# A grouped convolution and a dense layer with adapters, on one core: VectorE computes the scales of x for image n+2 behind the last low half of y, at the end of a step

## The chip, the core and the metric

The kernel runs on one core of a Trainium2 chip. TensorE (PE) multiplies matrices, VectorE (DVE) and ScalarE (ACT) work elementwise, GpSimd (POOL) is used here for maxima over the partitions, and SyncE (SP) issues the transfers. Each engine takes its instructions in order and waits on semaphores that the others raise. The metric is the device time of one launch in microseconds, median of several runs.

## The reference

There are 32 images of 128 channels by 2048 positions. Each goes through a convolution (9 taps, 4 groups of 32 channels, with a term of a condition and a bias), then through a dense layer 2048 to 2048 over the positions, with a bias and a low-rank adapter that depends on the channel's batch entry, and is added to x:

```python
out = lax.conv_general_dilated(x, weight, window_strides=(1,), padding=[(4, 4)],
                               dimension_numbers=('NCH', 'OIH', 'NCH'), feature_group_count=4)
out = out + ctx[:, :, None] + bias[None, :, None]
...
y = jnp.einsum('bsd,od->bso', x, weight) + bias
lo = jnp.einsum('bsr,bor->bso', jnp.einsum('bsd,brd->bsr', x, A), Bw) * LORA_SCALE
return y + jnp.where(use_lora, lo, jnp.zeros((), dtype=y.dtype))
...
x = x + ffn(cond(x, cond_128, ...), ...)
```

## The kernel before

All operands are float32. To use TensorE's 16-bit products the kernel splits each operand into a scaled high half and a low half in float16, and forms three products (high by high, high by low, low by high). The scale of an operand is a power of two taken from its largest magnitude.

Images are pipelined. In step n TensorE multiplies the dense layer of image n (`out_ps`, two passes of 16 blocks: chunks 0 and 1, then chunks 2 and 3) and puts the four group convolutions of image n+1 (`conv_ps`, line 939) between those blocks, after blocks 7, 15, 20 and 26. Image 0 and the halves of the weights make up a prologue; steps 1 and 30, 31 are written out, and steps 2 to 29 run as a loop whose body holds two steps. The order of the instructions on every engine is written by hand in a function `step` for each engine.

VectorE's part for one group g of image n+1 is: `combine_x` (lines 582 to 584, sums and differences of x in `yy_mem`), `low_x` (line 588, the low half of x, after ScalarE's high half, line 406), `conv_out` (lines 604, 607 and the transpose of line 596, after ScalarE's copy of line 413 from `conv_ps`), and `low_y` (line 615, the low half of y, after ScalarE's high half, line 426). Besides, it adds the finished chunks to the residual (`chunk_out`, line 656), selects the adapter (`select_b`, lines 666 and 668; `select_a`, lines 681 to 687), and prepares the scales of x for image n+2: `x_max` (line 557) reduces |x| to one value for each partition, GpSimd takes the maximum over the partitions (line 386, a drain, then line 388), and `x_scales` waits for it (`dve.wait_ge(amax_ready, arrived)`) and computes seven tiny operations (lines 564 to 571): `scl`, `inv`, `es` and `yb` of image n+2.

Who waits for what at the end of a step:

- TensorE starts the dense layer of image n+1 when `yl_ready` says that the low halves of all four groups of y are there (the last is `low_y(n+1, nxt, 3)`), when the adapter of A is selected, and when chunks 0 and 1 of image n have left `out_ps` (`evac`).
- The scales of image n+2 are first read by `high_x(n+2, par, 0)` on ScalarE and `low_x(n+2, par, 0)` on VectorE. TensorE reads their result in the first convolution of step n+1, behind block 7.

Of the kernel before, what the change touches and what calls it, by code (L numbers as in the profile page):

```python
# [80 lines left out]
def build(nc, xq_d, xr_d, wt_d, g_d, pack_d, la_d, lb_d, starts_d, bscr_d, out_d):  # L81
    from contextlib import ExitStack

    with ExitStack() as ctx:
# [67 lines left out]
        def xcol(par):  # L152
            return XB + 2 * par
# [65 lines left out]
        X1_PMAX, X_PMAX = 5, 9  # L219
# [313 lines left out]
        def _(dve):  # L533
            count = [0, 0]

            def link(ins):
                ins.then_inc(dve_chain, 1)
                count[1] += 1

            def settle():  # L540
                dve.wait_ge(dve_chain, count[0] + count[1])

            def scale_of(c, w):

                link(nc.vector.tensor_scalar(amax[:, c:c + w], amax[:, c:c + w], TINY, None, ALU.max))  # L545
                settle()
                link(nc.vector.tensor_scalar(pw[:, c:c + w], amax[:, c:c + w].bitcast(I32), EXP_MASK, None,
                                             ALU.bitwise_and))
                settle()
                link(nc.vector.tensor_scalar(inv[:, c:c + w], pw[:, c:c + w].bitcast(F32), 2.0 ** -TOP, None,  # L550
                                             ALU.mult))
                return nc.vector.tensor_scalar(scl[:, c:c + w].bitcast(I32), pw[:, c:c + w], -1.0, SCALE_BITS,
                                               ALU.mult, ALU.add)

            def x_max(n, par):
                dve.wait_ge(s_xq, 16 * n + 16)
                nc.vector.tensor_reduce(pmax[:, xcol(par):xcol(par) + 1], xq[:, 0:XROW], AX.X, ALU.max,
                                        apply_absolute_value=True).then_inc(pmax_ready, 1)

            def x_scales(n, par, arrived):  # L560
                c = xcol(par)
                dve.wait_ge(amax_ready, arrived)

                link(nc.vector.scalar_tensor_tensor(amax[:, c + 1:c + 2], amax[:, c:c + 1], cw[:, 0:1],  # L564
                                                    cmax[:, 1, bass.ds(n, 1)], ALU.mult, ALU.add))
                settle()
                link(scale_of(c, 2))
                settle()
                link(nc.vector.scalar_tensor_tensor(es[:, par:par + 1], inv[:, c:c + 1], scl[:, c + 1:c + 2],
                                                    inv[:, GX:GX + 1], ALU.mult, ALU.mult))  # L570
                nc.vector.tensor_scalar(yb[:, par, :], ctxb[:, :, bass.ds(n, 1)].rearrange("p g n -> p (g n)"),
                                        scl[:, c + 1:c + 2], None, ALU.mult).then_inc(sc_ready, 1)

            def combine_x(n, g):

                if not (isinstance(n, int) and n == 2 and g == 0):
                    dve.wait_ge(xl_ready, 4 * (n - 2) + g)
                base = g * XGROUP
                odd, even = xq[:, base + 1:base + 1 + PAIRS], xq[:, base + 1 + PAIRS:base + 1 + 2 * PAIRS]
                moved = xq[:, base:base + 2 * (PAIRS + 2)].rearrange("p (c t) -> p c t", c=2)[:, :, 0:PAIRS]  # L580
                both = xq[:, base + 1:base + 1 + 2 * PAIRS].rearrange("p (c t) -> p c t", c=2)
                nc.vector.tensor_tensor(comb[:, 0:2], moved, both, ALU.subtract)  # L582
                nc.vector.tensor_tensor(comb[:, 2], odd, even, ALU.add)
                nc.vector.tensor_tensor(comb[:, 3], odd, even, ALU.subtract).then_inc(c_ready, 1)  # L584

            def low_x(n, par, g):
                dve.wait_ge(xh_ready, 4 * (n - 2) + g + 1)
                nc.vector.scalar_tensor_tensor(xsp[:, g % 2, 1], comb, scl[:, xcol(par):xcol(par) + 1], xsp[:, g % 2, 0],  # L588
                                               ALU.mult, ALU.subtract).then_inc(xl_ready, 1)
# [61 lines left out]
            def chunk_out(n, par, c):  # L651
                h = c // 2
                dve.wait_ge(out_done, 4 * n + c + 1)
                dve.wait_ge(s_xr[h], 16 * n + 16)
                both = residual(n, h)[:, (c % 2) * CHUNK:(c % 2 + 1) * CHUNK]
                nc.vector.scalar_tensor_tensor(both, out_ps[:, c, :], oinv[:, par, c:c + 1], both, ALU.mult,  # L656
                                               ALU.add).then_inc(evac, 1)
# [185 lines left out]
            def step(n, par, warm=False):  # L843
                nxt = 1 - par
                first = not warm and n == 1
                more = warm or n < N - 1
                ahead = warm or n < N - 2
                if not first:
                    chunk_out(n - 1, nxt, 2)
                    chunk_out(n - 1, nxt, 3)  # L850
                if more:
                    combine_x(n + 1, 1)

                select_b(n, [0] if first else range(ADAPTERS))
                if more:
                    low_x(n + 1, nxt, 1)
                    if first:
                        stack_t(n, par)
                    conv_out(n + 1, nxt, 0)
                    combine_x(n + 1, 2)  # L860
                    if first:
                        select_b(n, [1])
                    low_y(n + 1, nxt, 0, first)
                    low_x(n + 1, nxt, 2)
                    conv_out(n + 1, nxt, 1)
                if not first:
                    stack_t(n, par)
                if more:
                    combine_x(n + 1, 3)
                    if first:  # L870
                        select_b(n, [2])
                    low_y(n + 1, nxt, 1, first)
                    low_x(n + 1, nxt, 3)
                    conv_out(n + 1, nxt, 2)
                    low_y(n + 1, nxt, 2, first)
                    select_a(n + 1)
                if ahead and not first:
                    x_max(n + 2, par)
                    x_scales(n + 2, par, n + X_PMAX)
                if more:  # L880
                    conv_out(n + 1, nxt, 3)
                chunk_out(n, par, 0)
                chunk_out(n, par, 1)
                if more:
                    low_y(n + 1, nxt, 3, first)
                if first:
                    x_max(n + 2, par)
                    x_scales(n + 2, par, n + X_PMAX)
                if ahead:
                    combine_x(n + 2, 0)  # L890
                    low_x(n + 2, par, 0)

# [8 lines left out]
            for n in range(LOOP1, N):  # L901
                step(n, n % 2)
# [198 lines left out]
```

## Time and profile before

| | |
|---|---|
| median of 3 runs | 1837.05 us (1834.79 to 1837.49) |
| the profiled execution, span from first to last instruction | 1820.9 us |
| TensorE busy | 1637.9 us, 90% |
| VectorE busy | 1197.6 us, 66% |
| ScalarE busy | 373.1 us, 20% |
| GpSimd busy | 43.3 us, 2% |
| DMA, mean over the span | 67 GB/s |
| mean granted clock of TensorE | 0.959 of full speed |

In a list by time, a row gives start, length, engine, line, operation, output and input; a row with "x2" merges two instructions, and square brackets hold the idle time ahead of it and who ended it. Matmuls overlap: a pair of 512 columns shows 0.59 us, while pairs follow each other every 0.43 us.

### The profile page before, as it was taken

How to read it: one execution, taken by the hardware profiler on the slowest of the kernel's cores; microseconds unless marked ns; L12 is line 12 of the kernel's file. 1: busy time of each engine (PE TensorE's matmuls, PEld its weight loads, DVE VectorE, ACT ScalarE, POOL GpSimd, SP SyncE). 2: the span in 40 equal slices, each digit the busy share in tenths (PEclk: the TensorE clock that was granted, in tenths of full speed). 3: DMA queues.
4: the chain of work that ended last, by engine and by line, in shares of the span. 5: the costliest groups of instructions: out<-in, count | busy, mean ns of one | idle time of the engine just before them, and what ended most of it. 6: DMA issues, size and time to landing. Idle time of an engine off the chain costs nothing.

```text
span 1820.9 us, 23406 instructions
## 1 busy us (share of the span) xinstructions
PE 1637.9 (90%) x8808; PEld 819.6 (45%) x8808; DVE 1197.6 (66%) x2101; ACT 373.1 (20%) x480; POOL 43.3 (2%) x86
## 2 busy tenths in 40 slices
PE   8598988888988888988889988889888889888899
PEld 5244444444544444544444444445444445444454
DVE  5698776766676766666766766656767666667661
ACT  3462221211221211211121211111212112111110
POOL 1211000000000000000000000000000000000000
PEclk9799999999999999999999999999999999999999
DMA  5911111110111110111111111111111101111111
GB/s 228 292 48 70 47 70 47 69 66 36 59 69 46 69 67 36 58 69 46 69 58 35 69 46 69 69 36 56 69 46 69 61 33 67 63 53 69 49 38 52
DMA packets 28101, 121.56 MB, mean 67 GB/s; under 512 B 3632, under 2 KB 5936, under 8 KB 22960
## 3 DMA queue, kind: packets, MB, share of 16 engines
q1 hardware_dynamic: 27504, 120.12, 18.5%
q10 hardware_dynamic: 576, 1.16, 0.2%
q8 instruction: 13, 0.21, 0.0%
q14 instruction: 8, 0.07, 0.0%
HBM read 87.11 MB, written 34.16 MB: 67 GB/s over the span
## 4 chain that ended last, share of the span: by engine, by line
issue 86%; PE 5%; DVE 4%; POOL 1%; ACT 1%; DMA 1%; POOLq 1%; DVEq 0%; ACTq 0%
PE out_ps L959 2%; PE out_ps L965 2%; PE out_ps L961 2%; DVE wst L640 1%; DMA bst<-in_lb 1%; ACT wst L458 1%; POOL amax L388 1%; DVE bsel L668 1%; POOLq L387 0%; DVE amax L545 0%; PE conv_ps L939 0%; DVE xsp L588 0%; DVE yy_mem L596 0%; DVE yy_mem L604 0%; DVE yy_mem L607 0%
## 5 line engine op out<-in xcount | busy, mean ns | idle before, releaser
L959 PE MATMUL out_ps<-wst,yt_mem 128*128 128x512 f16 x1984 | 609.3, 389 | 137.4 <-DVE yt_mem L615 135.8
L961 PE MATMUL out_ps<-wst,yt_mem 128*128 128x512 f16 x1984 | 606.8, 388 | 0.0
L965 PE MATMUL out_ps<-wst,yt_mem 128*128 128x512 f16 x1984 | 602.5, 386 | 0.0
L961 PEld LDWEIGHTS out_ps<-wst,yt_mem 128*128 128x128 f16 x1984 | 197.1, 99 | 250.4 <-issue 26.9
L959 PEld LDWEIGHTS out_ps<-wst,yt_mem 128*128 128x128 f16 x1984 | 160.8, 98 | 303.7 <-DVE wst L656 144.0
L604 DVE SCALAR_TENSOR_TENSOR yy_mem<-yy_mem,yb 128x256 f32<-128x256 f32 x240 | 105.5, 481 | 214.1 <-ACT yy_mem L413 214.1
L965 PEld LDWEIGHTS out_ps<-wst,yt_mem 128*128 128x128 f16 x1984 | 160.4, 98 | 181.4 <-issue 10.3
L588 DVE SCALAR_TENSOR_TENSOR xsp<-yy_mem,scl,xsp 128x1024 f16<-128x1024 f32 x120 | 154.0, 1283 | 74.2 <-ACT xsp L406 74.2
L406 ACT ACTIVATE xsp<-yy_mem,scl 128x1024 f16<-128x1024 f32 x120 | 137.8, 1149 | 296.1 <-DVE yy_mem L584 296.1
L413 ACT ACTIVATE yy_mem<-conv_ps,es 128x512 f32<-128x512 f32 x120 | 82.4, 687 | 527.2 <-PE conv_ps L939 525.9
L939 PE MATMUL conv_ps<-xsp,g_sp 128*128 128x256 f16 x1440 | 177.1, 273 | 10.1 <-DVE xsp L588 6.1
L426 ACT ACTIVATE yt_mem<-yy_mem 128x512 f16<-128x512 f32 x124 | 78.1, 630 | 505.3 <-DVE yy_mem L596 505.3
L939 PEld LDWEIGHTS conv_ps<-xsp,g_sp 128*128 128x128 f16 x1440 | 136.2, 98 | 46.5 <-issue 9.2
L668 DVE SCALAR_TENSOR_TENSOR bsel<-bst,b_mask,bsel 128x2048 bf16<-128x2048 bf16 x64 | 150.5, 2351 | 9.0 <-DVE bsel L666 4.5
L564 DVE SCALAR_TENSOR_TENSOR amax<-amax,cw,cmax 128x1 f32<-128x1 f32 x31 | 6.8, 219 | 207.2 <-POOL amax L388 198.6
L656 DVE SCALAR_TENSOR_TENSOR wst<-out_ps,oinv,wst 128x512 f32<-128x512 f32 x124 | 86.1, 736 | 20.9 <-PE out_ps L994 20.9
L607 DVE SCALAR_TENSOR_TENSOR yy_mem<-conv_ps,es,yy_mem 128x512 f32<-128x512 f32 x120 | 90.1, 751 | 4.3
L615 DVE TENSOR_TENSOR yt_mem<-yy_mem,yt_mem 128x512 f16<-128x512 f32 x116 | 79.6, 687 | 20.2 <-ACT yt_mem L426 20.2
L596 DVE STREAM_TRANSPOSE yy_mem<-yy_mem 128x512 f32<-128x512 f32 x124 | 88.2, 711 | 4.1
L952 PE MATMUL t_ps<-asel,yt_mem 128*128 128x32 f16 x496 | 90.7, 183 | 0.0
L954 PE MATMUL t_ps<-asel,yt_mem 128*128 128x16 f16 x496 | 86.4, 174 | 0.0
L582 DVE TENSOR_TENSOR yy_mem<-xq 128x512 f32<-128x512 f32 x120 | 81.2, 677 | 0.0
(96 smaller groups left out, 857.2 us busy)
## 6 DMA issues: line engine op xcount, KB each, us to landing
xq<-in_xq SPq DMA_DIRECT2D x32, 1026.5 KB, 4.9
wst<-in_xr SPq DMA_DIRECT2D x62, 512.0 KB, 3.7
out<-wst SPq DMA_DIRECT2D x62, 512.0 KB, 2.6
wst<-in_wt SPq DMA_DIRECT2D x8, 2048.0 KB, 15.8
bst<-b_parts_scratch SPq DMA_DIRECT2D x18, 64.0 KB, 8.9
yy_mem<-in_xr SPq DMA_DIRECT2D x2, 512.0 KB, 4.4
out<-yy_mem SPq DMA_DIRECT2D x2, 512.0 KB, 2.6
xsp<-in_g SPq DMA_DIRECT2D x1, 768.0 KB, 5.4
```

Of the source, the lines that this page charges most:

```text
L406: nc.scalar.activation(xsp[:, g % 2, 0], comb, ACT.Identity, scale=scl[:, xcol(par):xcol(par) + 1]).then_inc(xh_ready, 1)
L588: nc.vector.scalar_tensor_tensor(xsp[:, g % 2, 1], comb, scl[:, xcol(par):xcol(par) + 1], xsp[:, g % 2, 0], ALU.mult, ALU.subtract).then_i ...
L596: nc.vector.transpose(transposed(n, g), conv_buf(n, g).rearrange("p (k c) -> p k c", c=GC)).then_inc(yt_ready, 1)
L604: link(nc.vector.scalar_tensor_tensor(ys[:, i * PAIRS:(i + 1) * PAIRS], yt32[:, 0:PAIRS], b, yt32[:, PAIRS:J], ALU.add, op))
L607: link(nc.vector.scalar_tensor_tensor(ys, conv_ps[:, 0, :], es[:, par:par + 1], ys, ALU.mult, ALU.add))
L668: ins = nc.vector.scalar_tensor_tensor(bsel[:], bst3[:, a, :], m, bsel[:], ALU.mult, ALU.add)
L939: last = nc.tensor.matmul(conv_ps[:, c // 2, (c % 2) * PAIRS:(c % 2 + 1) * PAIRS], g_sp[:, gp, c, g, :], xsp[:, g % 2, xp, c, :], start=(i ...
L952: return nc.tensor.matmul(t_ps[:, 0:2 * RANK], yh, asel[:, k].rearrange("p s r -> p (s r)"), start=(k == 0), stop=False)
L954: return nc.tensor.matmul(t_ps[:, 0:RANK], yl, asel[:, k, 0, :], start=False, stop=(k == KT - 1))
L959: nc.tensor.matmul(out_ps[:, c, :], yh, w_part(c, k, 0), start=(k == 0), stop=False)
L961: nc.tensor.matmul(out_ps[:, c, :], yh, w_part(c, k, 1), start=False, stop=False)
L965: nc.tensor.matmul(out_ps[:, c, :], yl, w_part(c, k, 0), start=False, stop=False)
```

## The change

In steps 2 to 29 `x_scales(n + 2, ...)` stood right behind `x_max(n + 2, par)`, ahead of `conv_out(n + 1, nxt, 3)`. It now stands behind `low_y(n + 1, nxt, 3)` and ahead of `combine_x(n + 2, 0)`. `x_max` stays where it was. Step 1, which had both at the end already, keeps its order; steps 30 and 31 have neither. No instruction is added or removed, and TensorE's, ScalarE's, GpSimd's and SyncE's orders are the same.

```diff
@@ -876,7 +876,6 @@
                     select_a(n + 1)
                 if ahead and not first:
                     x_max(n + 2, par)
-                    x_scales(n + 2, par, n + X_PMAX)
                 if more:
                     conv_out(n + 1, nxt, 3)
                 chunk_out(n, par, 0)
@@ -885,8 +884,8 @@
                     low_y(n + 1, nxt, 3, first)
                 if first:
                     x_max(n + 2, par)
+                if ahead:
                     x_scales(n + 2, par, n + X_PMAX)
-                if ahead:
                     combine_x(n + 2, 0)
                     low_x(n + 2, par, 0)
```

VectorE at the end of the loop's second step, before: the maximum of x (L557), then the first of the scales' operations (L564 waits for GpSimd).

```order
L556 ISA
L557 TENSOR_REDUCE pmax<-xq 128x1
L562 REGISTER_ALU
L564 ISA
L564 SCALAR_TENSOR_TENSOR amax<-amax,cw,cmax 128x1
L541 REGISTER_ALU
L545 TENSOR_SCALAR amax<-amax 128x2
L541 REGISTER_ALU
L547 TENSOR_SCALAR pw<-amax 128x2
```

The same place after: behind the maximum stand the last group's output of the convolution (L604, L607), its transpose (L596), two chunks of the output (L656) and the low half of y (L615).

```order
L556 ISA
L557 TENSOR_REDUCE pmax<-xq 128x1
L601 REGISTER_ALU
L604 SCALAR_TENSOR_TENSOR yy_mem<-yy_mem,yb 128x256 x2
L541 REGISTER_ALU
L607 SCALAR_TENSOR_TENSOR yy_mem<-conv_ps,es,yy_mem 128x512
L541 REGISTER_ALU
L596 STREAM_TRANSPOSE yy_mem<-yy_mem 128x512
L654 ISA
L656 SCALAR_TENSOR_TENSOR wst<-out_ps,oinv,wst 128x512 x2
L615 TENSOR_TENSOR yt_mem<-yy_mem,yt_mem 128x16x32
L562 REGISTER_ALU
```

The wait for GpSimd (with L564) has moved from ahead of L604 to behind L615.

VectorE between the low half of y and the first group of image n+2 (L582 to L588), before:

```order
L654 ISA
L656 SCALAR_TENSOR_TENSOR wst<-out_ps,oinv,wst 128x512 x2
L615 TENSOR_TENSOR yt_mem<-yy_mem,yt_mem 128x16x32
L582 TENSOR_TENSOR yy_mem<-xq 128x512
L583 TENSOR_TENSOR yy_mem<-xq 128x256
L584 TENSOR_TENSOR yy_mem<-xq 128x256
L588 SCALAR_TENSOR_TENSOR xsp<-yy_mem,scl,xsp 128x1024
```

And after, where the last of the scales' operations stand ahead of that group:

```order
L552 TENSOR_SCALAR scl<-pw 128x2
L541 REGISTER_ALU
L569 SCALAR_TENSOR_TENSOR es<-inv,scl 128x1
L571 ISA
L571 TENSOR_SCALAR yb<-ctxb,scl 128x4
L582 TENSOR_TENSOR yy_mem<-xq 128x512
L583 TENSOR_TENSOR yy_mem<-xq 128x256
L584 TENSOR_TENSOR yy_mem<-xq 128x256
L588 SCALAR_TENSOR_TENSOR xsp<-yy_mem,scl,xsp 128x1024
```

Everything from L564 to L571 now stands between L615 and L582.

## Rows read from the trace of the kernel before

**Rows 1.** The page's first line: the span.

```profile
span 1820.9 us, 23406 instructions
```

**Rows 2.** All waits: engine, line, waited for: us in total, times, longest.

```profile
PE out_ps L959 <- DVE yt_mem L615: 135.8, 28, 5.1
```

**Rows 3.** In order of time, TensorE, 820 to 900 us: one step.

```profile
832.54 0.59 PE L994 MATMUL out_ps<-bsel,tt 128*128 128x512 bf16 x2
837.88 1.03 PE L959 MATMUL out_ps<-wst,yt_mem 128*128 128x512 f16 x2 [4.75 <-DVE yt_mem L615]
...
842.23 0.59 PE L965 MATMUL out_ps<-wst,yt_mem 128*128 128x512 f16 x2
...
850.76 1.47 PE L939 MATMUL conv_ps<-xsp,g_sp 128*128 128x256 f16 x12
...
887.96 0.59 PE L994 MATMUL out_ps<-bsel,tt 128*128 128x512 bf16 x2
```

**Rows 4.** In order of time, VectorE, 820 to 880 us.

```profile
823.19 2.29 DVE L557 TENSOR_REDUCE pmax<-xq 128x1 f32<-128x2053 f32 x1
832.25 0.22 DVE L564 SCALAR_TENSOR_TENSOR amax<-amax,cw,cmax 128x1 f32<-128x1 f32 x1 [6.77 <-POOL amax L388]
...
833.45 0.88 DVE L604 SCALAR_TENSOR_TENSOR yy_mem<-yy_mem,yb 128x256 f32<-128x256 f32 x2
...
837.06 0.68 DVE L615 TENSOR_TENSOR yt_mem<-yy_mem,yt_mem 128x512 f16<-128x512 f32 x1
...
838.60 0.42 DVE L584 TENSOR_TENSOR yy_mem<-xq 128x256 f32<-128x256 f32 x1
...
865.13 0.88 DVE L604 SCALAR_TENSOR_TENSOR yy_mem<-yy_mem,yb 128x256 f32<-128x256 f32 x2 [5.90 <-ACT yy_mem L413]
```

**Rows 5.** In order of time, GpSimd and ScalarE, the same stretch.

```profile
831.72 0.38 POOL L388 PARTITION_ALL_REDUCE amax<-xmax  x1 [5.96 <-issue]
...
825.83 0.69 ACT L413 ACTIVATE yy_mem<-conv_ps,es 128x512 f32<-128x512 f32 x1 [4.92 <-PE conv_ps L939]
```

**Rows 6.** TensorE in order of time: first and last of the 28 stalls.

```profile
233.81 1.03 PE L959 MATMUL out_ps<-wst,yt_mem 128*128 128x512 f16 x2 [4.87 <-DVE yt_mem L615]
...
1723.53 1.04 PE L959 MATMUL out_ps<-wst,yt_mem 128*128 128x512 f16 x2 [4.96 <-DVE yt_mem L615]
```

**Rows 7.** In order of time, end of step 30: TensorE, then VectorE.

```profile
1772.82 0.59 PE L994 MATMUL out_ps<-bsel,tt 128*128 128x512 bf16 x2
...
1775.49 0.59 PE L965 MATMUL out_ps<-wst,yt_mem 128*128 128x512 f16 x2
...
1766.84 0.88 DVE L604 SCALAR_TENSOR_TENSOR yy_mem<-yy_mem,yb 128x256 f32<-128x256 f32 x2 [3.50 <-ACT yy_mem L413]
...
1770.46 0.68 DVE L615 TENSOR_TENSOR yt_mem<-yy_mem,yt_mem 128x512 f16<-128x512 f32 x1
```

**Rows 8.** TensorE's granted clock, by stretch: us, busy of each engine, PEclk, DMA.

```profile
838.00:842.00 4.00, 4.00 (x12) 1.43 (x12) 2.69 (x5) 1.15 (x1) 0.00 (x0) 0.50 0.52 186
...
1728.00:1820.00 92.00, 88.58 (x489) 42.93 (x487) 41.09 (x73) 9.27 (x13) 0.00 (x0) 1.00 0.13 49
```

**Rows 9.** In order of time, end of step 1 and into step 2: VectorE, TensorE.

```profile
184.27 0.22 DVE L564 SCALAR_TENSOR_TENSOR amax<-amax,cw,cmax 128x1 f32<-128x1 f32 x1 [7.44 <-POOL amax L388]
...
189.47 0.72 PE L939 MATMUL conv_ps<-xsp,g_sp 128*128 128x256 f16 x5 [3.59 <-DVE xsp L588]
```

**Rows 10.** In order of time, prologue: VectorE and GpSimd at work together.

```profile
45.71 1.28 DVE L640 SCALAR_TENSOR_TENSOR wst<-wst,scl 128x1024 f16<-128x1024 f32 x1
...
47.52 1.66 POOL L367 TENSOR_TENSOR bst<-bst 128x784 bf16<-128x784 f32 x1 [7.53 <-issue]
...
128.48 2.47 DVE L640 SCALAR_TENSOR_TENSOR wst<-wst,scl 128x1024 f16<-128x1024 f32 x2
...
128.66 1.31 POOL L343 PARTITION_ALL_REDUCE amax<-pmax  x1 [6.68 <-DVE pmax L557]
...
152.32 1.38 DVE L584 TENSOR_TENSOR yy_mem<-xq 128x256 f32<-128x256 f32 x1
```

## The prediction, written before the changed kernel ran

> **What bounds the kernel now.** I read the page's busy shares first: TensorE is busy for 90% of the span and VectorE for 66%, so TensorE is the engine to follow, and what counts is what keeps it idle or slow. The list of all waits then names one place: TensorE waits 28 times for VectorE's line 615, 135.8 us in all [rows 2]. That is once a step, so the next view is one step in order of time. TensorE's last pair of a step starts at 832.54 and its first matmul of the next at 837.88, 4.75 us of it idle until VectorE's L615 [rows 3]. The reader is to see why L615 is late. VectorE ends the maximum of x at 823.19 + 2.29 = 825.48, then sits until 832.25 for GpSimd [rows 4], whose reduction ends at 831.72 + 0.38 = 832.10 [rows 5]. Only then come the scales, and L604, L607, the transpose, two chunks and L615 behind them, to 837.06 + 0.68 = 837.74. TensorE starts 0.14 us later. But the data for L604 had been there since ScalarE's L413 ended at 825.83 + 0.69 = 826.52 [rows 5]. So the path that sets the step's end is: maximum, GpSimd, scales, L604 to L615, dense layer. Nothing of image n+1 needs the scales of image n+2.
>
> There is a second cost: after the stall TensorE's pairs take 1.03 us instead of 0.59 [rows 3], and the granted clock is 0.50 from 838 to 842 us, the lower level, 1.2 GHz, against 1.00 in a stretch of 92 us with no such stall ahead [rows 8].
>
> **The change part by part.** The seven operations are the same; they move behind L615. The sum is made for 28 steps (2 to 29) and for what a boundary between two steps costs.
>
> A boundary without a stall is in the trace: at the end of step 30, which has no scales to compute, TensorE goes from the last L994 pair at 1772.82 to the L965 pair of block 1 at 1775.49, 2.67 us [rows 7]. From there to the step's last L994 the full clock gives 887.96 - 842.23 = 45.73 us [rows 3]. A step without stall or slow clock is thus 45.73 + 2.67 = 48.40 us. The 28 stalls begin new steps at 233.81 up to 1723.53, so the mean step is 1489.72 / 27 = 55.18 us [rows 6]. The excess is 6.78 us a step: 4.85 us of idle time as the trace counts it (135.8 / 28), and 1.93 us that are nearly all half clock. In the step shown it is 842.23 - 832.54 - 2.67 = 7.02 us.
>
> Does it all go? VectorE without the scales in between: L604 starts when ScalarE is done, at 826.52 plus about 0.1. From L604's start to L615's end it takes 837.74 - 833.45 = 4.29 us [rows 4], so L615 ends at 830.9. Step 30 confirms this order: L604 at 1766.84, having waited for ScalarE, L615 done at 1771.14, that is 4.30 us, and two chunks among them without waiting for TensorE [rows 7]. TensorE's last pair starts at 832.54 and the next would follow 0.43 us later, at 832.97, so L615 has 2.1 us in hand. In step 30 it was likewise done 1.68 us before the last pair even started. The maximum of x stays ahead of L604 and ends at 825.48, 1.0 us before L604 could start: it is hidden, and if it were late by up to 3.1 us TensorE would still not see it. The stall goes, and with it the reason for the slow clock.
>
> What is late next? The scales now wait behind L615, from 830.9 to the same 832.25, and cost VectorE 833.45 - 832.25 = 1.20 us, then combining, ScalarE's high half and L588. Step 1 shows that whole chain in the new order: from L564 at 184.27 to the convolution it releases at 189.47, 5.20 us [rows 9]. There TensorE did wait 3.59 us, because in step 1 the maximum of x too stands at the end. With the scales at 832.25 the operands are ready at 837.45. TensorE reaches that convolution at 832.54 + 2.67 + (850.76 - 842.23) = 843.74 [rows 3, 7]. Margin 6.3 us. So the moved wait costs nothing. VectorE, after that, is later against TensorE by some tenths to 1 us up to the next convolution's output; it has 5.90 us idle ahead of the second one [rows 4], and that absorbs it. The residual's and output's transfers are issued after the chunks of L656, which come earlier than before, and the load of x follows combine_x of group 3, which keeps its place against TensorE: nothing is added on SyncE, and no DMA of GpSimd is passed.
>
> One cost the loop of before does not show: VectorE and GpSimd now work side by side in the 6.5 us of the reduction, where VectorE sat still. The prologue has both. GpSimd's reduction took 1.31 us instead of 0.38 beside a VectorE operation with two inputs in SBUF, and VectorE kept its pace (2.47 us for two, where one takes 1.28) [rows 10]. The other way round, L584 took 1.38 us beside a GpSimd operation on 512 columns, 0.42 us alone [rows 4]. The idle stretch ahead of a GpSimd instruction (7.53 us before 47.52) did not slow VectorE's L640 inside it, 1.28 us. So the bounds for one collision are 0 and 0.96 us on either engine. GpSimd's reduction is 0.38 us long and starts at 831.72, after L615's end; the tiny copy ahead of it stands right behind the maximum of x, before L604. I take 0; even 0.96 us lies inside the 2.1 and 6.3 us of margin.
>
> The Trainium skill ("SBUF — State Buffer", section "Who interferes with whom") says that a VectorE instruction with two SBUF inputs contends with a GpSimd instruction that reads SBUF, and the one that comes second waits for the whole of the other. The prologue's rows agree in both directions. Read strictly it speaks against the change only if GpSimd's reduction holds the port over its whole 6 us, and that is the second rival below.
>
> Sum: 28 x 6.78 = 189.8 us off. The last two steps, step 1, the prologue and the 3.59 us of step 2 stay. Span 1820.9 - 189.8 = 1631.1 us [rows 1]; the median of the runs lies 16.15 us above the span, so 1647.2 us.
>
> **The rivals.**
>
> *The margin at the boundary is eaten, and a small stall stays.* If all of the two-input operations between L604 and L615 were slowed by 0.96 us (three of them, L604 twice and L615: 2.9 us) TensorE would stall for 0.8 us, and at worst lose the slow-clock 1.9 us as well: 28 x 0.8 = 22 to 28 x 2.7 = 76 us back, 1670 to 1723 us. Against it: GpSimd's reduction of 0.38 us is too short to meet all three.
>
> *GpSimd's reduction locks VectorE out for its whole length.* Then L604 waits until about 832.25 anyway, and all that is won is that the scales' 1.20 us stand behind L615: 28 x 1.20 = 34 us, 1803 us. In every reduction of the loop VectorE was idle, so the loop can't exclude it. Against it: L640 at 45.71 ran at its usual length in such a stretch, and the L343 at 128.66 did not slow VectorE.
>
> *Slower: GpSimd starved.* The same contention, with GpSimd losing: VectorE's work keeps the reduction from finishing, the scales come late by D, and VectorE stands in the wait with `combine_x` and `low_x` of the next image queued behind it. TensorE then stalls at the first convolution by D - 6.3 us. It is slower than before once D is over 6.3 + 4.85 = 11.2 us (the slow clock is paid in both cases), which means a reduction of 18 us instead of 6.6. At D = 13 it is 28 x 1.8 = 50 us more, 1887 us. The prologue's worst is 0.93 us more, so this is remote.
>
> *The change does nothing.* That would need another wait to end last at the same time as L615, such as the chunks in `out_ps`; step 30 shows none. 1837 us.
>
> A clock that falls under a load without pauses would act as a partial case too. The 92 us at 1.00 [rows 8] speak against it, but they are the longest such stretch there is.
>
> **How the numbers follow.** The stated forecast has 0.86, the small stall 0.06, the lock 0.03, no effect 0.02, slower 0.02, a clock that gives part back 0.01. The likeliest gives 1647 us. Its own uncertainty is the 0.1 us in a step's length, 3 us in all, and run-to-run spread of 2 to 3 us. I widen upwards to the lower end of the small stall: 1640 to 1670. A change under about 0.2% can't be told from none by a measurement of this kernel; the chances are 0.96 faster, 0.02 the same, 0.02 slower.
>
> **What would show it right or wrong.** In the profile after: TensorE's wait for L615 is gone from the list of waits; steps in the loop are 48.4 us apart; VectorE's wait for GpSimd is still there once a step, but 1.3 us long in the loop instead of 6.77; L604 of group 3 waits for ScalarE; the granted clock is 1.00 through the loop; the pair of VectorE's L588 and TensorE's first L939 shows no wait except in step 2. It is wrong if L604 still starts behind GpSimd's reduction (lock), if TensorE waits at L959 for L615 or L656 (margin), if it waits at L939 for L588 (late scales), or if steps come out longer than 48.4 us with no wait in them (clock).

## The result, and the profile after

The changed kernel takes 1636.35 us (median of 4 runs, 1636.15 to 1637.21) against 1836.05 us before (4 runs, 1834.79 to 1837.49): a ratio of 0.8917, 95% interval 0.8904 to 0.893. It is faster by 199.7 us, where 190 were forecast, and lies 3.65 us below the stated range of 1640 to 1670. The way it got there is the predicted one. What missed is one term at the end of the sum, from the span to the median, and the experiments below say why.

The page of the profiled execution after (its time was 1636.42 us, its span 1634.6):

```profile
span 1634.6 us, 23420 instructions
PE 1588.6 (97%) x8808; PEld 811.2 (50%) x8808; DVE 1197.5 (73%) x2101; ACT 373.1 (23%) x480; POOL 44.0 (3%) x86
```

The count of instructions in that line differs between executions of one program too (23374 in another one of before). VectorE's busy time is what it was (1197.6 before); the same work now lies in a shorter span. TensorE's fell by 49.3 us although it does the same matmuls, as it spends less time at half clock. In the list of all waits after (engine and line, waited for: us in total, times, longest) the row TensorE to L615 of [rows 2] is not there any more, and VectorE's wait for GpSimd is:

```profile
POOL amax L388 <- issue: 178.9, 29, 7.2
DVE yy_mem L604 <- ACT yy_mem L413: 172.5, 59, 5.3
DVE amax L564 <- POOL amax L388: 51.6, 29, 7.9
```

One step's end after, VectorE, GpSimd, then TensorE, each in order of time, with VectorE's L588 between TensorE's last two rows (compare [rows 3 to 5]; TensorE's lines are numbered one lower after, so L958 is the L959 of before and L938 the L939):

```profile
754.37 2.28 DVE L557 TENSOR_REDUCE pmax<-xq 128x1 f32<-128x2053 f32 x1
757.74 0.88 DVE L604 SCALAR_TENSOR_TENSOR yy_mem<-yy_mem,yb 128x256 f32<-128x256 f32 x2 [1.08 <-ACT yy_mem L413]
...
761.36 0.68 DVE L615 TENSOR_TENSOR yt_mem<-yy_mem,yt_mem 128x512 f16<-128x512 f32 x1
763.69 0.22 DVE L564 SCALAR_TENSOR_TENSOR amax<-amax,cw,cmax 128x1 f32<-128x1 f32 x1 [1.65 <-POOL amax L388]
...
763.17 0.38 POOL L388 PARTITION_ALL_REDUCE amax<-xmax  x1 [6.24 <-issue]
...
763.72 0.59 PE L993 MATMUL out_ps<-bsel,tt 128*128 128x512 bf16 x2
764.15 0.59 PE L958 MATMUL out_ps<-wst,yt_mem 128*128 128x512 f16 x2
...
767.57 1.28 DVE L588 SCALAR_TENSOR_TENSOR xsp<-yy_mem,scl,xsp 128x1024 f16<-128x1024 f32 x1 [1.31 <-ACT xsp L406]
...
774.92 1.47 PE L938 MATMUL conv_ps<-xsp,g_sp 128*128 128x256 f16 x12
```

The reader is to see four things. L604 starts behind ScalarE and not behind GpSimd. L615 is done at 762.04, 2.11 us before TensorE begins the next step at 764.15, which follows its last pair at the usual 0.43 us. And GpSimd is as slow as ever, 6.24 us idle ahead of its reduction; the wait for it is 1.65 us instead of 6.77, because VectorE did other work in the meantime. Last, VectorE's L588, the last operand of TensorE's first convolution, is done at 768.85, 6.07 us before TensorE asks for it at 774.92. The scales' L564 start 28 times in the loop, from 231.20 to 1537.88 us, so the steps are 1306.68 / 27 = 48.40 us apart. The granted clock between 229.5 and 1590 us is 1.00, where it was 0.96 (busy time of TensorE's matmuls, its weight loads, VectorE, ScalarE, GpSimd, then clock, DMA share and GB/s):

```profile
229.50:1590.00 1360.50, 1360.50 (x7786) 691.86 (x7784) 1020.40 (x1824) 283.89 (x364) 15.70 (x55) 1.00 0.18 65
```

The same stretch before:

```profile
229.50:1590.00 1360.50, 1240.27 (x6831) 615.75 (x6832) 900.57 (x1608) 250.33 (x321) 13.60 (x48) 0.96 0.16 57
```

### The profile page after: what moved, and what is told of

Read it like the earlier page. It is cut to its first block, busy times and chain, and to the rows that moved or that the text cites. A ratio compares the mean times of both kernels' runs of the same rounds, so it can differ in the third digit from the quotient of the medians.

```text
span 1634.6 us, 23420 instructions
## 1 busy us (share of the span) xinstructions
PE 1588.6 (97%) x8808; PEld 811.2 (50%) x8808; DVE 1197.5 (73%) x2101; ACT 373.1 (23%) x480; POOL 44.0 (3%) x86
## 4 chain that ended last, share of the span: by engine, by line
PE 88%; DVE 4%; issue 4%; ACT 1%; DMA 1%; POOL 1%; ACTq 0%; DVEq 0%; POOLq 0%
PE out_ps L958 26%; PE out_ps L964 25%; PE out_ps L960 25%; PE conv_ps L938 9%; PE out_ps L993 2%; DVE wst L640 1%; DMA bst<-in_lb 1%; ACT wst L458 1%; DVE bsel L668 1%; PE conv_ps L927 1%; PE t_ps L951 0%; DVE xsp L588 0%; DVE amax L545 0%; PE t_ps L953 0%; DVE yy_mem L584 0%
## 5 line engine op out<-in xcount | busy, mean ns | idle before, releaser
L958 PE MATMUL out_ps<-wst,yt_mem 128*128 128x512 f16 x1984 | 590.4, 379 | 1.6 <-DVE yy_mem L656 1.6
L960 PE MATMUL out_ps<-wst,yt_mem 128*128 128x512 f16 x1984 | 590.7, 379 | 0.0
L964 PE MATMUL out_ps<-wst,yt_mem 128*128 128x512 f16 x1984 | 589.9, 378 | 0.0
L960 PEld LDWEIGHTS out_ps<-wst,yt_mem 128*128 128x128 f16 x1984 | 192.6, 97 | 236.4 <-issue 1.8
L964 PEld LDWEIGHTS out_ps<-wst,yt_mem 128*128 128x128 f16 x1984 | 158.8, 97 | 176.4 <-issue 1.4
L958 PEld LDWEIGHTS out_ps<-wst,yt_mem 128*128 128x128 f16 x1984 | 161.2, 97 | 156.8 <-issue 3.4
L604 DVE SCALAR_TENSOR_TENSOR yy_mem<-yy_mem,yb 128x256 f32<-128x256 f32 x240 | 105.6, 482 | 172.5 <-ACT yy_mem L413 172.5
L588 DVE SCALAR_TENSOR_TENSOR xsp<-yy_mem,scl,xsp 128x1024 f16<-128x1024 f32 x120 | 153.9, 1283 | 74.3 <-ACT xsp L406 74.3
L938 PE MATMUL conv_ps<-xsp,g_sp 128*128 128x256 f16 x1440 | 177.9, 273 | 9.1 <-DVE xsp L588 6.6
L938 PEld LDWEIGHTS conv_ps<-xsp,g_sp 128*128 128x128 f16 x1440 | 136.5, 98 | 45.3 <-issue 7.7
L656 DVE SCALAR_TENSOR_TENSOR wst<-out_ps,oinv,wst 128x512 f32<-128x512 f32 x124 | 86.0, 735 | 22.6 <-PE out_ps L993 22.6
L615 DVE TENSOR_TENSOR yt_mem<-yy_mem,yt_mem 128x512 f16<-128x512 f32 x116 | 79.6, 686 | 20.2 <-ACT yt_mem L426 20.2
L607 DVE SCALAR_TENSOR_TENSOR yy_mem<-conv_ps,es,yy_mem 128x512 f32<-128x512 f32 x120 | 90.1, 751 | 4.3
L596 DVE STREAM_TRANSPOSE yy_mem<-yy_mem 128x512 f32<-128x512 f32 x124 | 88.1, 711 | 4.1
L582 DVE TENSOR_TENSOR yy_mem<-xq 128x512 f32<-128x512 f32 x120 | 81.1, 676 | 0.0
L951 PEld LDWEIGHTS t_ps<-asel,yt_mem 128*128 128x128 f16 x496 | 48.2, 97 | 59.1 <-issue 0.3
```

What stands on the lines that cost most here:

```text
L596: nc.vector.transpose(transposed(n, g), conv_buf(n, g).rearrange("p (k c) -> p k c", c=GC)).then_inc(yt_ready, 1)
L604: link(nc.vector.scalar_tensor_tensor(ys[:, i * PAIRS:(i + 1) * PAIRS], yt32[:, 0:PAIRS], b, yt32[:, PAIRS:J], ALU.add, op))
L607: link(nc.vector.scalar_tensor_tensor(ys, conv_ps[:, 0, :], es[:, par:par + 1], ys, ALU.mult, ALU.add))
L938: last = nc.tensor.matmul(conv_ps[:, c // 2, (c % 2) * PAIRS:(c % 2 + 1) * PAIRS], g_sp[:, gp, c, g, :], xsp[:, g % 2, xp, c, :], start=(i ...
L951: return nc.tensor.matmul(t_ps[:, 0:2 * RANK], yh, asel[:, k].rearrange("p s r -> p (s r)"), start=(k == 0), stop=False)
L958: nc.tensor.matmul(out_ps[:, c, :], yh, w_part(c, k, 0), start=(k == 0), stop=False)
```

## Experiments

Twelve runs were made in three groups, each group on one chip with runs of the kernel before beside it. The kernel before took 1829.3, 1831.9 and 1832.0 us there, against 1836.05 in the first comparison. Where a time is set against the changed kernel's 1636.35 us of the first comparison, some us are thus uncertain, and the distance between steps is the surer measure.

### The kernel before once more: where 16 us went

No edit.

> The kernel before, unchanged, once more. Theory (the lost 14 us): the profiled execution of before was a short one. Its steps ran at half clock for less than those of the timed executions; every other execution of before then has a span of about 1833 to 1836 us, under 2 us below its own time, at a lower mean clock than 0.959 (about 0.950), and its steps in the loop are about 55.6 us apart instead of 55.18, with the same stall of about 4.9 us in each. Rival: some 16 us of every launch of before really lie outside the span (1820.9 against 1837), and the change took them away; then this run's spans are near 1821 with times near 1837.

Measured: 1829.54 us (12 runs, 1823.05 to 1831.91), ratio to the kernel before beside it 0.9999 (0.9987 to 1.0011). Each of these executions lists its span beside its time, and so do the 33 of the kernel before that ran beside the three groups. In all 45 the time is 1.7 to 1.9 us above the span; the spans go from 1821.3 to 1833.1 us. The profiled execution of before, 1820.9 us, lies below every one of them. Its 1837.05 us were the median of other executions, so 1837.05 - 1820.9 = 16.15 us was not "what lies around the span". Its clock points to a short execution of the same kind as the others: at 0.959 it stands next to the two shortest of the 45, with 1821.3 and 1821.8 us at 0.958.

Its page's first line:

```profile
span 1829.8 us, 23374 instructions
```

Its waits:

```profile
PE out_ps L959 <- DVE yt_mem L615: 137.4, 28, 5.1
```

And in order of time, TensorE behind the first and the last stall:

```profile
236.42 1.03 PE L959 MATMUL out_ps<-wst,yt_mem 128*128 128x512 f16 x2 [4.90 <-DVE yt_mem L615]
...
1731.73 1.04 PE L959 MATMUL out_ps<-wst,yt_mem 128*128 128x512 f16 x2 [4.88 <-DVE yt_mem L615]
```

This execution is 8.9 us longer than the one of before, with stalls of nearly the same length (137.4 us in all against 135.8). Its steps are 1495.31 / 27 = 55.38 us apart, 0.20 more than [rows 6] gave, 5.6 us in all; the first stall ends 2.6 us later, and 0.7 us come behind the last. Step by step, the executions repeat a few lengths: about 56.3, 55.5, 55.0 and 54.7 us. Six steps of this execution are longer than 56.1 us, against four of the profiled one of before. The stalls differ by a few tenths; what differs more is how long TensorE stays at half clock behind them (in the profiled execution of before the first pair at full speed starts 2.6 us behind the first pair after the stall up to 617.62, and 6.0 us behind it after the stall up to 781.71). The theory holds in its core: the profiled execution of before was a short one, with less time at half clock, at 0.959 against 0.952. But the 2.6 us ahead of the first stall were not expected, and the other spans (1833 to 1836 us) and the steps (55.6 us) were put too high for this chip.

### TensorE kept at work through its stall

The kernel before, with this ahead of the waits at the start of steps 2 to 30:

```diff
+WARM = 24
...
+                if warm or n == N - 2:
+                    for _ in range(WARM):
+                        nc.tensor.matmul(t_ps[:, 128:512], g_sp[:, 0, 0, 0, :], wst16[:, 0:384], start=True, stop=True)
                 pe.wait_ge(yl_ready, 4 * n)
```

> The kernel before, with 24 matmuls of 384 columns, whose result nobody reads, ahead of TensorE's wait at the start of steps 2 to 30, so that TensorE works through some 3.9 us of its stall. The stall's cause stays. Theory: a stall costs its idle time (about 5.0 us) and then a stretch at half clock; with TensorE at work the clock stays 1.00 and only the second part goes: 1.9 us x 28 = 53 us by the profiled execution of before, 2.4 x 28 = 67 us if the timed executions lose more there: 1770 to 1785 us. Rival: the slow pairs behind the stall do not come from the pause but from something else (weight loads, VectorE's or the transfers' traffic at a step's start): time stays at 1836, or rises where the added matmuls are in the way.

Measured: 1775.62 us, ratio 0.9713 (0.9695 to 0.9732): 53.7 us less than the 1829.27 us beside it. In order of time, TensorE at one boundary:

```profile
764.05 4.06 PE L1003 MATMUL t_ps<-wst,g_sp 128*128 128x384 f16 x24
769.07 0.60 PE L960 MATMUL out_ps<-wst,yt_mem 128*128 128x512 f16 x2 [0.95 <-DVE yt_mem L616]
```

The step still starts when L615 (here L616) is done, but its first pair takes 0.60 us, not 1.03: full clock behind 0.95 us of pause. The steps are (1677.74 - 234.62) / 27 = 53.45 us apart, which is 48.40 for the work and 5.05 for the stall. So a step of before splits into 48.40 us of work, 5.05 us of stall and 1.9 us (53.7 / 28) of half clock, as the prediction had split it, and the time lies in the expected 1770 to 1785 us. The Trainium skill ("TensorE: Matmul & The Clock Gate", section "HAM oscillation — how this bites in real kernels") describes kernels that pay for a pause in each iteration twice, once waiting and once at half clock; these rows agree, with 1.9 us a step for the second part.

### The scales one place earlier

The changed kernel, `x_scales` ahead of the last low half of y:

```diff
                 chunk_out(n, par, 1)
+                if ahead and not first:
+                    x_scales(n + 2, par, n + X_PMAX)
                 if more:
                     low_y(n + 1, nxt, 3, first)
                 if first:
                     x_max(n + 2, par)
+                if first:
+                    x_scales(n + 2, par, n + X_PMAX)
                 if ahead:
-                    x_scales(n + 2, par, n + X_PMAX)
```

> The changed kernel, with the scales in steps 2 to 29 ahead of the last low half of y instead of behind it (behind the two chunks). VectorE then waits for GpSimd to about 0.4 us ahead of TensorE's boundary, computes the scales in 1.20 us and the low half in 0.68. Theory: the cost of a place is what its chain runs over TensorE's boundary: about 1.4 us of stall a step, 28 x 1.4 = 39 us, with the clock staying at 1.00 behind so short a pause: 1675 us. Rival: any pause brings the half clock, 1.9 us more a step: 1729 us. Second rival: the two chunks ahead of the wait already free TensorE and the low half is not what it waits for: 1636 us.

Measured: 1677.18 us, ratio 0.9158 (0.9143 to 0.9173), 40.8 us above the changed kernel. The steps are (1578.42 - 232.03) / 27 = 49.87 us apart, 1.47 more than 48.40, which gives 41 us for 28 steps. VectorE's L564 and L615, and TensorE:

```profile
728.94 0.22 DVE L564 SCALAR_TENSOR_TENSOR amax<-amax,cw,cmax 128x1 f32<-128x1 f32 x1 [2.21 <-POOL amax L388]
...
730.14 0.68 DVE L615 TENSOR_TENSOR yt_mem<-yy_mem,yt_mem 128x512 f16<-128x512 f32 x1
...
730.96 0.60 PE L961 MATMUL out_ps<-wst,yt_mem 128*128 128x512 f16 x2 [1.43 <-DVE yt_mem L615]
```

A stall of 1.1 to 1.6 us a step, and full clock behind it: only the overrun is paid. What TensorE waits for at the boundary is the low half of y, so the place behind it is the first free one.

### The maximum too at the end

The changed kernel, `x_max` directly ahead of `x_scales` in every step:

```diff
-                if ahead and not first:
-                    x_max(n + 2, par)
...
-                if first:
+                if ahead:
                     x_max(n + 2, par)
-                if ahead:
                     x_scales(n + 2, par, n + X_PMAX)
```

> The changed kernel, with the maximum of x too at the end of steps 2 to 29 (the order that step 1 has). The maximum then starts 2.1 us ahead of TensorE's boundary, GpSimd's result is there 9 us later, and the operands of the next convolution 5.2 us behind that, about 12.0 us behind the boundary, where TensorE asks for them at 10.8. Theory: 1.0 to 1.3 us of stall a step at the first convolution (L938), 28 to 36 us, clock 1.00: 1664 to 1673 us; this shows that it matters that the maximum kept its early place. Rival: as step 2 shows, 4 us of stall and the half clock behind it, up to 6 us a step: 1800 us. Second rival: no stall, since VectorE is free earlier: 1636 us.

Measured: 1718.53 us, ratio 0.9392 (0.937 to 0.9415), 82 us above the changed kernel. Steps are (1630.90 - 245.60) / 27 = 51.31 us apart. The place of the stall was right, its size was not:

```profile
747.91 0.19 POOL L386 TENSOR_TENSOR xmax<-pmax,zero 128x1 f32<-128x1 f32 x1 [44.89 <-DVE pmax L557]
754.90 0.38 POOL L388 PARTITION_ALL_REDUCE amax<-xmax  x1 [6.80 <-issue]
...
760.71 1.48 PE L935 MATMUL conv_ps<-xsp,g_sp 128*128 128x256 f16 x12 [2.15 <-DVE xsp L588]
```

TensorE waits 2.1 to 3.2 us at the first convolution (2.5 in the mean) instead of 1.0 to 1.3. Most of the difference is GpSimd: from the copy's start to the reduction's end it takes 7.37 us here and 7.8 in the mean of the loop, where the changed kernel needs 6.7 (6.80 in the step shown above). A step costs 2.9 us more in all. The 0.4 us beyond the wait are in part half clock, which followed in four of the 28 steps, behind waits of 2.3 to 3.0 us. Why GpSimd is slower at this place was not tried. What the run shows is that keeping the maximum at its early place is worth 82 us.

### The maximum of step 1 early too

```diff
-                if ahead and not first:
+                if ahead:
                     x_max(n + 2, par)
...
-                if first:
-                    x_max(n + 2, par)
```

> The changed kernel once more, beside the others on one chip. Theory: 1636 us, span within 2 us of the time, loop steps 48.4 us apart at a clock of 1.00, spread under 2 us since no stall in the loop depends on the clock. Rival (16 us outside the span in before, of which the change left 2): the same time, so this run alone does not part them; it gives the measure for the kernel that moves the maximum in step 1.

> The changed kernel, with the maximum of x for image 3 ahead of the last group's output in step 1 too, as in every other step. In step 1 the scales come so late that TensorE waits 4.06 us at the first convolution of step 2. GpSimd does the low halves of y in this step and ends the last at about 2.3 us before the maximum ends. Theory: GpSimd's work then is the limit and 2.3 us of the 4.06 go: 1634 us, 0.14% less than the changed kernel. Rival: GpSimd's queue holds the reduction (it now stands between no other work, but the low halves run longer beside VectorE's maximum and outputs), or the maximum delays the last group's output by as much: the time stays within 0.5 us of the changed kernel's or is above it.

Measured on one chip: the changed kernel 1635.91 us (ratio 0.8939, 0.8922 to 0.8955), with steps 48.40 us apart as expected, but a spread of 2.7 us (1633.52 to 1636.26) where under 2 was expected. With the early maximum it is 1631.68 us (0.8918, 0.8902 to 0.8934). The span of the profiled execution is 1631.4 us, and TensorE's wait in step 2 is 2.56 us, 1.5 less than 4.06:

```profile
190.85 1.37 PE L936 MATMUL conv_ps<-xsp,g_sp 128*128 128x256 f16 x11 [2.56 <-DVE xsp L588]
```

The direction is as expected, but 1.5 us of the wait go and not 2.3. GpSimd's copy does start 2.24 us earlier (177.17 against 179.41), but 7.88 us pass idle between it and the reduction instead of 7.23. The medians are 4 us apart where 2.3 were expected. The intervals of the two ratios overlap, so the size is not settled.

### How late may the scales be?

Four kernels make GpSimd's result later. The first two put one or two more reductions (each with a drain) ahead of the real one:

```diff
                     nc.gpsimd.drain()
+                    for _ in range(2):
+                        nc.gpsimd.partition_all_reduce(xtra[:], xmax[:], P, RMAX)
+                        nc.gpsimd.drain()
                     nc.gpsimd.partition_all_reduce(amax[:, c:c + 1], xmax[:], P, RMAX).then_inc(amax_ready, 1)
```

> The changed kernel, with one more maximum over the partitions and a drain on GpSimd ahead of the real one in every step (its result is not used), which makes the scales late by D, about 6 us. Theory: the moved wait has 6.1 to 6.3 us in hand before TensorE would notice at the first convolution of the next step, so the time stays at 1636 to 1640 us (D - 6.2, up to 0.3 us a step). Rival (the moved wait is what TensorE will meet next, with VectorE's other work queued behind it): a stall of some us in every step, over 1700 us.

> The changed kernel, with two more maxima over the partitions and drains on GpSimd ahead of the real one, D about 12 us. Theory: TensorE stalls D - 6.2, about 6 us, at the first convolution of each of the 28 steps and then pays about 2 us at half clock: 28 x 8 = 224 us, 1860 us, slower than the kernel before; the point at which the moved wait costs more than it won is D near 11 us. Rival (the margin is larger, because VectorE and TensorE have other slack in the step): under 1700 us.

Measured: 1635.66 us (ratio 0.8931, 0.8916 to 0.8946) and 1637.43 us (0.8941, 0.8926 to 0.8955). The first figure is the expected one for the wrong reason, the second is far off. GpSimd in order of time, with two more:

```profile
754.93 0.19 POOL L387 TENSOR_TENSOR xmax<-pmax,zero 128x1 f32<-128x1 f32 x1 [40.68 <-DVE pmax L561]
761.30 0.38 POOL L390 PARTITION_ALL_REDUCE xtra<-xmax  x1 [6.19 <-issue]
761.86 0.35 POOL L390 PARTITION_ALL_REDUCE xtra<-xmax  x1 [0.17 <-issue]
762.38 0.35 POOL L392 PARTITION_ALL_REDUCE amax<-xmax  x1 [0.17 <-issue]
```

A reduction behind a reduction costs 0.55 us, the drain between them included. The 6 us stand only between the copy and the first of them. So these runs made the scales 0.5 and 1.1 us late and did not reach the margin. They changed the question: is it the change of the kind of instruction that costs? The next two kernels pay it more often, by one or two more rounds of reduction, drain, copy, drain:

```diff
+                    for _ in range(1):
+                        nc.gpsimd.partition_all_reduce(xtra[:], xmax[:], P, RMAX)
+                        nc.gpsimd.drain()
+                        nc.gpsimd.tensor_tensor(xtra[:], xmax[:], zero[:], ALU.add)
+                        nc.gpsimd.drain()
```

> The changed kernel with one more round of reduction, drain, tiny copy, drain on GpSimd ahead of the real reduction, so that the change of kind is paid twice and the scales are late by D, about 6.8 us. Theory: the moved wait has 6.1 to 6.3 us in hand before TensorE asks for the next image's first operands; the stall is D - 6.1, 0.3 to 1.2 us a step at L939's place: 1645 to 1670 us. Rival (the wait holds up VectorE's other work, which TensorE meets earlier, or later in the step): a stall of over 3 us a step, over 1720 us.

> As the run before, with two such rounds, D about 13.5 us. Theory: TensorE stalls D - 6.1, about 7.4 us, at the first convolution of each of the 28 steps and pays about 2 us at half clock behind it: 28 x 9.4 = 263 us over the changed kernel, 1899 us, slower than the kernel before; the moved wait costs more than it won from D near 11 us on. Rival (more slack than that in the step): under 1836 us.

Measured: 1928.85 us (ratio 1.0534, 1.0506 to 1.0562) and 2343.14 us (1.28, 1.2776 to 1.2824). With one more round, GpSimd and then TensorE's first convolution of the next step:

```profile
763.67 0.19 POOL L387 TENSOR_TENSOR xmax<-pmax,zero 128x1 f32<-128x1 f32 x1 [37.58 <-DVE pmax L563]
770.04 0.38 POOL L390 PARTITION_ALL_REDUCE xtra<-xmax  x1 [6.18 <-issue]
778.04 0.18 POOL L392 TENSOR_TENSOR xtra<-xmax,zero 128x1 f32<-128x1 f32 x1 [7.62 <-issue]
784.26 0.38 POOL L394 PARTITION_ALL_REDUCE amax<-xmax  x1 [6.04 <-issue]
...
790.07 2.31 PE L944 MATMUL conv_ps<-xsp,g_sp 128*128 128x256 f16 x10 [8.09 <-DVE xsp L594]
```

The way back costs as well: 7.62 us idle ahead of a copy behind a reduction. One round is thus not 6.8 us late but 14.4 (copy to last reduction's end 20.97 us instead of 6.6), and two rounds are 29. Both times in the expectations are too low for that reason. With the measured delay the rule holds: D - 6.2 is 8.2 us, the row shows 8.09, and steps are (1841.51 - 264.35) / 27 = 58.41 us apart, 10.0 more than 48.40, that is the stall and 1.8 us of half clock. With two rounds the stall is 21 to 23 us. This is what the slower rival of the prediction describes, though here added instructions make the scales late and not VectorE's work beside GpSimd: the moved wait turns the gain into a loss of 5%.

### The cause attacked at GpSimd

If the change of kind of instruction (copy, then reduction) is what costs, the kernel before needs no new order on VectorE. GpSimd's loop is written out so that its waits are constants, and takes the maxima directly:

```diff
-            def step(n, par, warm=False):
-                if warm or n < N - 2:
-                    c = xcol(par)
-                    pool.wait_ge(pmax_ready, n + X_PMAX)
-                    nc.gpsimd.tensor_tensor(xmax[:], pmax[:, c:c + 1], zero[:], ALU.add)
-                    nc.gpsimd.drain()
-                    nc.gpsimd.partition_all_reduce(amax[:, c:c + 1], xmax[:], P, RMAX).then_inc(amax_ready, 1)
-
-            steps(pool, step)
+            for n in range(1, N - 2):
+                col(xcol(n % 2))
```

> The kernel before, its order on VectorE untouched, but GpSimd's loop is written out and takes the maximum over the partitions straight from the per-partition maxima, without the tiny copy (L386) and the drain ahead of it. The runs with more reductions showed 0.55 us for each further one behind another, and 6.0 to 6.2 us idle only between the copy and the first. Theory: those 6 us come with the change from one kind of GpSimd instruction to the other; without it the reduction is there about 0.6 us behind the maximum, VectorE's wait of 6.77 us shrinks to under 1.5, L615 ends about 0.6 us ahead of TensorE's boundary, and the time falls to that of the changed kernel, 1632 to 1640 us, by quite another edit. Rival: the 6 us belong to every reduction that has to wait, whatever ran before it; then the time stays at 1836 less at most 28 x 0.3 us.

Measured: 1629.83 us, ratio 0.8896 (0.8883 to 0.891), 2 us below the expected range. GpSimd, VectorE and TensorE at one step's end (line numbers have moved by 7: L557 is the L564 of before, L608 the L615):

```profile
750.85 0.35 POOL L343 PARTITION_ALL_REDUCE amax<-pmax  x1 [47.95 <-DVE pmax L550]
...
751.35 0.22 DVE L557 SCALAR_TENSOR_TENSOR amax<-amax,cw,cmax 128x1 f32<-128x1 f32 x1 [0.59 <-POOL amax L343]
...
756.17 0.68 DVE L608 TENSOR_TENSOR yt_mem<-yy_mem,yt_mem 128x512 f16<-128x512 f32 x1
...
757.82 0.59 PE L987 MATMUL out_ps<-bsel,tt 128*128 128x512 bf16 x2
758.26 0.59 PE L952 MATMUL out_ps<-wst,yt_mem 128*128 128x512 f16 x2
```

The reduction takes 0.35 us and VectorE waits 0.59 us for it. The low half of y is done 1.41 us ahead of the boundary, where 0.6 was expected, with the scales still in their old place. This edit takes away three things at once: the copy, its drain and the loop's waits with a register. The runs above part them: a drain between two reductions left 0.17 us idle, and with added rounds the 6 to 8 us came back between copy and reduction with no wait on a register between them. So the stall of before came from GpSimd's change of kind, and VectorE's order decided that TensorE had to wait for it.

The Trainium skill ("GPSIMD Engine Reference", section "Instruction dispatch") says that the first call to freshly loaded code costs about 6 us more on GpSimd, without an instruction in the profile. The rows agree on the size, 6.0 to 7.6 us, and show that it comes back with each change between the copy and the reduction within a step; that code is loaded there is the page's account, which no run here shows by itself. One change shows no cost: the copy at 825.57 starts 0.09 us behind the maximum of x although a reduction ran before it, after a wait of 49.64 us. Whether GpSimd makes the change while it waits, no run tried.

Last, both edits and the early maximum of step 1 together:

> The changed kernel with the maximum of step 1 early and GpSimd's reduction direct (both edits together). Theory: the loop has no stall left to lose, so the direct reduction brings nothing there; in step 1 GpSimd still changes from its low halves of y to the reduction, so 2.6 us of wait in step 2 stay: 1631 to 1632 us, the same as the kernel with the early maximum alone. Rival: VectorE's earlier scales free other work and the loop's steps get shorter than 48.4 us: under 1625 us. It would say that TensorE's own work is not the bound of the changed kernel.

Measured: 1631.35 us (ratio 0.8908, 0.8895 to 0.8921), a time as expected and not different from the kernel before with the direct reduction beside it (0.8883 to 0.891). TensorE's wait in step 2 is 1.03 us, where 2.6 were expected:

```profile
189.19 1.48 PE L929 MATMUL conv_ps<-xsp,g_sp 128*128 128x256 f16 x12 [1.03 <-DVE xsp L581]
```

The change of kind (6.49 us idle) now starts at the end of GpSimd's low halves and no longer waits for the maximum. In the kernel before with the direct reduction that wait is gone. There the maximum stays late in step 1, the last low half of y is therefore done 1.2 us earlier, and the reduction ends 1.81 us earlier. Both kernels have no stall left in the loop; TensorE's own 48.4 us a step are the bound. The edit at GpSimd alone is therefore as good as the change, or a little better (1629.83 against 1635.91 and 1636.35, on other chips): it also takes TensorE's wait out of step 2.

## Why the prediction was right and where it failed

Right, each by its own row: the path of the step's end (L604 now waits for ScalarE, with 1.08 us); L615's slack (2.1 us, measured 2.11); the maximum hidden; the length of a step without a stall (48.40, measured 48.40); the scales' new wait (1.3 us, measured 1.3 to 1.9) and its price of nothing; the convolution's margin (6.3 us, measured 6.07: TensorE is there at 774.92, which is 763.72 + 11.20 as computed, and L588 is done at 768.85); the point from which it turns slower (D of 11.2; by the last runs D - 6.2 + 1.8 equals the old excess of 6.9 at 11.3, an estimate between the measured delays of 1.1 and 14.4 us). The collision of VectorE and GpSimd cost nothing: the reduction keeps 0.38 us and the operations of VectorE their lengths.

**The step that failed is the one from the span to the median**: "the median of the runs lies 16.15 us above the span". It took the difference of two executions for a constant around each. The runs show 1.8 us around the span, in all 45. The other 14.35 us are a difference between executions: the profiled one of before was short. Most of what such a difference consists of goes with the stalls. In the longer execution of before, 5.6 of the 8.9 us lay in the loop, about 4 of them at half clock behind the stalls and 1.6 in longer stalls; 2.6 us lay ahead of it, where nothing was changed. The executions of the first comparison have no spans on record, so that their 14.35 us were made up in the same way is inferred. Carried over whole, the term put the time 14.35 us too high.

A second, smaller term ran the other way: the span came out at 1634.6 instead of 1631.1 us. Of these 3.5 us, 3.0 lie ahead of the loop: TensorE leaves its wait in step 2 at 192.44 us, against 189.47 [rows 9]. Nothing was changed there, and the other execution of the kernel before has it at 192.05, so this part of the difference between executions stays. The clock (third figure from the end) of two stretches ahead of it, in the profiled execution of before:

```profile
143.00:148.00 5.00, 4.37 (x27) 2.59 (x28) 4.33 (x9) 1.72 (x2) 0.00 (x0) 1.00 0.00 0
170.00:178.00 8.00, 8.00 (x42) 3.71 (x41) 6.01 (x8) 0.92 (x2) 1.35 (x2) 1.00 0.16 66
```

And in that of the changed kernel:

```profile
143.00:148.00 5.00, 3.54 (x17) 2.11 (x18) 4.37 (x7) 1.72 (x2) 0.00 (x0) 0.74 0.16 66
170.00:178.00 8.00, 8.00 (x33) 3.43 (x32) 5.49 (x8) 1.32 (x2) 1.48 (x2) 0.83 0.00 0
```

The profiled execution of before had full clock in both, the changed kernel's had not, and nor had the other execution of before (0.73 and 0.84). Where the last 0.5 of the 3.5 us lie was not looked for. 1647.2 - 14.35 + 3.5 = 1636.35 us, the measured time. The gain itself, 28 x 6.78 = 189.8 us, was taken from the short execution; against the medians it is 193.6 us on one chip (1829.54 - 1635.91, 6.9 a step) and 199.7 us in the first comparison (7.1 a step).

The range was too narrow below because it took the difference of 16 us as known. The spread of the runs shown (1834.79 to 1837.49) gave no hint that a profiled execution could lie 14 us lower; the two figures side by side did. Nor did the prediction give a chance to the rival that the 16 us were a difference between executions.

## What to carry to other kernels

Put a wait for a slow helper as late in the instruction stream as its first reader allows, and compute both margins: that of what now runs ahead of it, and that of what is queued behind it. A stall of TensorE costs its length and, where it is long enough for the clock to fall, the half clock behind it; filling the pause shows the second part alone. When a profiled execution and the median of the timed ones differ by more than the usual offset, don't carry the difference over before you have asked where it lies: here most of it was time behind the stalls, and went with them.

## What the runs showed of the hardware

- GpSimd: a partition reduction behind another costs 0.55 us, but 5.8 to 6.6 us pass idle ahead of it when a tiny elementwise copy and a drain stand before it (6.7 to 7.9 in step 1 and with the maximum at the end of every step), and 6.9 to 8.3 us ahead of a copy behind a reduction. The direct reduction took 0.35 us. A copy of 0.19 us thus cost the kernel before a stall in every step: without it and its drain the time is 202 us shorter (1832.04 to 1629.83).
- TensorE's clock: pauses of 0.8 to 1.6 us at the boundary left the next pair at full clock (0.60 us); of 28 pauses of 2.1 to 3.2 us four were followed by half clock; behind pauses of 4.7 to 5.1 us the first pair took 1.03 us (once 0.91), and 2.6 to 6.0 us passed until the first pair at full speed.
- The same program's executions differ by up to 12 us in span (1821.3 to 1833.1) while it stalls in each step (45 executions), and by 3.7 us (1631.7 to 1635.4, nine executions) once it doesn't.
